# Spline tables with rows of five kernel pairs, and row gathers written out, in a four-layer graph network

## The chip, the cores and the metric

The kernel runs on one core of a Trainium2 chip. The metric is the time of one execution on the device in microseconds (us), as the median of several runs. One execution was also recorded by the hardware profiler; the rows below are of that one.

## The reference, cut to what matters

A graph with 3,125 nodes and 100,000 edges goes through four layers. Each computes a layer norm and ReLU of the nodes' 32 features, a message per edge, a sum of the messages per node, and adds the result. The change lies mainly in layer 1, a spline convolution over a 5 x 5 x 5 grid of kernels:

```python
def spline_basis(pseudo):                      # [E, 3] in [0, 1]
    pos = pseudo * (KS - 1)                    # KS = 5
    i0 = jnp.clip(jnp.floor(pos), 0, KS - 2).astype(jnp.int32)
    frac = pos - i0
    basis = jnp.prod(jnp.where(combos[None] == 1, frac[:, None, :], 1.0 - frac[:, None, :]), axis=-1)
    idx = jnp.sum((i0[:, None, :] + combos[None]) * strides, axis=-1)   # strides 25, 5, 1
    return (basis, idx)                        # 8 corners per edge

def spline_conv(x, row, col, basis, idx, W, b):
    z = jnp.einsum('ni,kio->nko', x, W).reshape(N * K, Fout)            # K = 125
    gathered = z[col[:, None] * K + idx]
    msg = jnp.einsum('es,eso->eo', basis, gathered)
    out = jax.ops.segment_sum(msg, row, num_segments=N)
    ...
h = elu(spline_conv(ones, row, col, basis, idx, stn1_w, stn1_b))
h = elu(spline_conv(h, row, col, basis, idx, stn2_w, stn2_b))           # 64 features, "2" below
t = elu(h @ stn3_w + stn3_b) @ stn4_w + stn4_b
basis2, idx2 = spline_basis(clip(pseudo + t[col] - t[row], 0, 1))
out = spline_conv(x, row, col, basis2, idx2, conv_w, conv_b)            # 32 features, "3" below
```

Layers 0, 2 and 3 compute other messages per edge (an equivariant product, nine grid kernels, a weighted mean); each also needs rows of one of the edge's nodes.

## The kernel before

The edges are sorted by node into 816 tiles of 128 edges, an edge per SBUF partition. The phases run one after the other, each in a block of programs for the five engines. Ahead of them all stand 800 scatters on POOL (line 254) that write the sorted edge records to DRAM, written out without a loop.

**Tables.** `table_block` builds, for each of the spline convolutions 2 and 3, a table in DRAM: for every node all kernels applied to its features. The nodes go in 25 tiles of 125. Per tile PE multiplies the node features, split into bf16 parts and stacked (`hst`), with the stacked kernels (`wst`). A chunk is a slice of the 25 kernels of one first grid coordinate k0, in one PSUM bank of five; it takes three matmuls over 128 rows for 64 features, and two, over 128 and over 64 rows, for 32. ACT and DVE take the chunks in turn and copy each to one or two places in `zst` (lines 1045 to 1059): a table row holds the pair of kernels (k0, k0+1), so the inner k0 are copied twice. A row index is k0 * 25 + i1 * 5 + i2, with 4 * 25 = 100 rows per node. SP stores `zst` in four quarters per tile, one for each k0 of a pair, in DMAs of 112 and 13 partitions (line 1022); a quarter waits for its chunks, and ACT and DVE wait for the store of the quarter that they overwrite.

**Gathers.** `local_phase` (phases e2 and e3 for the spline tables, e5 for layer 3) and `edge_phase` (e0 for layer 0, e4 for layer 2) fetch the edges' rows by indirect DMAs on POOL, 128 rows each. They go in groups of G tiles: 4 in e2, 8 elsewhere. Three row buffers in `local_phase`, two in `edge_phase`. POOL runs a loop over rounds; since the address of the indices has to be fixed, it first copies the group's indices to a small window (lines 688 and 528), waits for its own copy, and then issues the gathers from there:

```python
gp.tensor_copy(win[:, x, :], idx[:, bass.ds((3 * i + x) * G, G)]).then_inc(s["window"], 1)
gp.wait_ge(s["window"], 3 * i + (x + 1))
gp.nop(nofuse=True)
```

The first groups of each phase stand ahead of the loop. Before a buffer is filled again POOL waits for the message that was made of it (in e5 for its scatter). A gathered row of e2 and e3 is seven consecutive table rows: the four pairs of an edge's eight corners lie at offsets 0, 1, 5 and 6, and rows 2 to 4 are not read. DVE makes a one-hot matrix of the edges' nodes (line 708), waits for the rows, multiplies by the eight weights (line 956), adds in three steps (lines 961, 963), and PE adds the messages up per node (line 725). In e4 DVE multiplies (line 1463) and reduces (line 1466); in e0 the message is a longer chain on DVE with matmuls between (lines 1265, 1296, 1300).

The indices are computed on DVE: `spline_weights` (lines 436 to 462, once before the first convolution and once after layer 0) and `add_node` (line 1104) for the spline tables, `idx1s` and `idx1d` (lines 391, 392) once for the others.

Of the kernel before, what the change touches and what calls it, by code (L numbers as in the profile page):

```python
# [36 lines left out]
KR = 100  # L37
# [16 lines left out]
def build(nc, A, out):  # L54
    with ExitStack() as ctx:
# [11 lines left out]
        z2_tab = dram("z2_tab", (N * KR, 128))  # L67
        z3_tab = dram("z3_tab", (N * KR, 64))
# [14 lines left out]
        idx1s = sb("idx1s", [EP, TE], I32)  # L83
        idx1d = sb("idx1d", [EP, TE], I32)
# [351 lines left out]
        def spline_weights(v, s, base, pseudo, with_node, spline_tmp):  # L436
# [20 lines left out]
            done(v.scalar_tensor_tensor(kn, i0[:, :, 0], 5.0, i0[:, :, 1], ALU.mult, ALU.add))  # L457
            done(v.scalar_tensor_tensor(kn, kn, 5.0, i0[:, :, 2], ALU.mult, ALU.add))
            if with_node:
                done(v.scalar_tensor_tensor(kn, dstf, float(KR), kn, ALU.mult, ALU.add))  # L460
# [33 lines left out]
        def edge_phase(name, G, on_act, on_act_s, gathers, F, extra, quad, rest, more):  # L494
# [9 lines left out]
            rows, wins = {}, {}  # L504
            for key, table, idx, ng, run in gathers:
                rows[key] = carve(EP, [2, G * ng, run])
                wins[key] = carve(EP, [2, G * ng], I32)
                for x in range(2):
                    s[f"{key}{x}"] = sem(f"{name}_{key}{x}")
# [13 lines left out]
            with nc.Block() as block:  # L523
                @block.gpsimd
                def _(gp):
                    def gather(x, i):
                        for key, table, idx, ng, run in gathers:
                            o = gp.tensor_copy(wins[key][:, x, :], idx[:, bass.ds((2 * i + x) * (G * ng), G * ng)])
                        o.then_inc(s["window"], 1)
                        gp.wait_ge(s["window"], 2 * i + (x + 1))  # L530
                        gp.nop(nofuse=True)
                        for key, table, idx, ng, run in gathers:
                            for k in range(G * ng):
                                gp.indirect_dma_start(rows[key][:, x, k, :], None, table, bass.IndirectOffsetOnAxis(  # L534
                                    ap=wins[key][:, x, k:k + 1], axis=0)).then_inc(s[f"{key}{x}"], 16)

                    for x in range(2):
                        gather(x, 0)
                    with gp.Fori(1, PAIRS) as i:
                        for x in range(2):  # L540
                            gp.wait_ge(s[f"message{x}"], i)
                            gather(x, i)
# [127 lines left out]
        def local_phase(name, G, table, idx, run, F, message):  # L670
# [5 lines left out]
            win = carve(EP, [3, G], I32)  # L676
# [7 lines left out]
            with nc.Block() as block:  # L684
                @block.gpsimd
                def _(gp):
                    def gather(x, i):
                        gp.tensor_copy(win[:, x, :], idx[:, bass.ds((3 * i + x) * G, G)]).then_inc(s["window"], 1)  # L688
                        gp.wait_ge(s["window"], 3 * i + (x + 1))
                        gp.nop(nofuse=True)  # L690
# [4 lines left out]
                    for x in range(3):  # L695
                        gather(x, 0)
                    with gp.Fori(1, ROUNDS) as i:
                        for x in range(3):
                            gp.wait_ge(s[f"message{x}"] if message else s[f"scattered{x}"], i if message else i + 1)
                            gather(x, i)  # L700
# [243 lines left out]
        def spline_conv(env):  # L944


            s, F, G, msg, rows = env["s"], env["F"], env["G"], env["msg"], env["rows"]
            prods = carve(EP, [3, G, 8, F])
# [687 lines left out]
```

## Time and profile before

| | |
|---|---|
| median of 3 runs | 10,600.96 us (10,589.98 to 10,609.73) |
| the profiled execution | 10,605.86 us |
| its span, first to last instruction | 10,604.1 us |
| mean granted TensorE clock | 0.732 |
| busy share: PE, DVE, ACT, POOL | 50%, 57%, 26%, 61% |
| moved by software DMA queues | 716.76 MB |
| moved by hardware DMA queues | 286.17 MB |

Shares of busy time are means over phases with different limits. The phases follow each other in the span, so each can be read by itself: who is busy there, and who waits for whom. POOL is busy with an indirect DMA while it writes the descriptors; the transfer itself comes after. A weight load (PEld) can lie beside a matmul (PE). The clock is given as a share of 2.4 GHz; 0.50 is the lower level, 1.2 GHz.

### The profile page before, as it was taken

Reading aid. Unit: us, or ns where it says so; the run is one execution under the profiler, and the core shown is the slowest. Engines: PE = TensorE matmul, PEld = TensorE weight load, DVE = VectorE, ACT = ScalarE, POOL = GpSimd, SP = SyncE. Lnnn points to the kernel's source line nnn. Section 1 sums busy time; section 2 is a strip of 40 time slices with the busy share of each in tenths; the row PEclk is TensorE's granted clock in tenths of the full one; section 3 lists DMA queues with packets and bytes.
Section 4 is the critical chain, followed back from the end, with each engine's and each line's share of the span. In section 5 each row is a group of like instructions: output and inputs, shape, how many; then the busy total and the mean of one; then the engine's idle time right before and its main releaser. Section 6 shows DMA issues by size and latency. Waiting matters only on the chain. (4 is left out here: it accounts for less than half of the span.)

```text
span 10604.1 us, 89427 instructions
## 1 busy us (share of the span) xinstructions
PE 5288.8 (50%) x22501; PEld 3170.4 (30%) x22502; DVE 6086.1 (57%) x8911; ACT 2764.9 (26%) x6710; POOL 6416.6 (61%) x6424
## 2 busy tenths in 40 slices
PE   5000035662222228888888877423335777743333
PEld 3000034442222214444444442222222333322222
DVE  5000077336777768888888874444547888831111
ACT  0000001330000006666666653100004565520000
POOL 3777700006777747777777740577756777757775
PEclk9999997785555557777878775555557999965555
DMA  1000000898888841111111116655553333320001
GB/s 30 4 4 4 4 16 8 262 307 266 270 266 264 267 122 18 18 19 18 18 18 18 18 10 212 200 157 157 157 127 86 91 90 89 90 29 12 13 12 11
DMA packets 341243, 1003.34 MB, mean 95 GB/s; under 512 B 156160, under 2 KB 191918, under 8 KB 328451
## 3 DMA queue, kind: packets, MB, share of 16 engines
q0 software_dynamic: 260608, 716.76, 26.0%
q1 hardware_dynamic: 80598, 286.17, 8.5%
q8 instruction: 13, 0.21, 0.0%
q14 instruction: 24, 0.19, 0.0%
HBM read 748.90 MB, written 252.76 MB: 94 GB/s over the span
## 5 line engine op out<-in xcount | busy, mean ns | idle before, releaser
L645 PE MATMUL ps<-work 128*128 128x391 bf16 x11424 | 2254.4, 362 | 411.6 <-DVE work L564 329.4
L725 PE MATMUL ps<-work 128*64 128x125 f32 (+2 forms) x4896 | 1104.9, 415 | 2656.0 <-DVE work L963 1863.7
L692 POOL DMA_INDIRECT work<-z_tab,work x1632 | 1828.3, 1120 | 665.6 <-issue 427.2
L725 PEld LDWEIGHTS ps<-work 128*64 128x64 f32 (+2 forms) x4896 | 859.8, 190 | 2902.7 <-issue 2818.9
L645 PEld LDWEIGHTS ps<-work 128*128 128x128 bf16 x11424 | 1203.5, 107 | 1517.2 <-issue 609.9
L606 ACT ACTIVATE work<-work 128x96 bf16<-128x96 bf16 x4488 | 1211.4, 359 | 118.1 <-DVE work L571 114.7
L956 DVE TENSOR_TENSOR work<-work,basis 128x1024 f32<-128x1024 f32 x612 | 723.7, 1224 | 882.5 <-DMA work<-z_tab,work 882.5
L534 POOL DMA_INDIRECT work<-zl_tab,work x816 | 1000.8, 1226 | 308.0 <-issue 230.9
L254 POOL DMA_INDIRECT rec_tab<-basis,idx1s x800 | 949.3, 1187 | 361.4 <-issue 243.5
L534 POOL DMA_INDIRECT work<-h_tab,work x816 | 806.3, 988 | 318.8 <-issue 241.2
L692 POOL DMA_INDIRECT work<-y_tab,work x816 | 812.9, 996 | 306.6 <-issue 229.7
L708 DVE TENSOR_TENSOR work<-iota_n,recs 128x500 f32<-128x500 f32 (+1 forms) x408 | 382.1, 937 | 1042.6 <-PE ps L725 988.6
L1265 PE MATMUL ps<-work 65*128 65x384 f32 x1632 | 832.6, 672 | 287.7 <-DVE work L1300 284.4
L688 POOL COPY work<-idxz 128x4 int32 (+3 forms) x306 | 95.5, 312 | 1402.7 <-ACTq L684 1401.2
L534 POOL DMA_INDIRECT work<-t_tab,work x816 | 788.8, 967 | 248.7 <-issue 247.1
L1040 PE MATMUL ps<-work,nodeT 128*125 128x448 bf16 (+1 forms) x1500 | 576.7, 467 | 372.8 <-ACT work L1063 283.9
L391 DVE CAST idx1s<-recs 128x816 int32<-128x816 f32 x1 | 0.9, 907 | 1131.8 <-DMA recs<-rec_tab 1131.8
L961 DVE TENSOR_TENSOR work<-work 128x1024 f32<-128x1024 f32 x612 | 586.5, 958 | 21.0
L1265 PEld LDWEIGHTS ps<-work 65*128 65x128 f32 x1632 | 402.0, 255 | 627.6 <-DVE work L1300 388.2
L1086 DVE COPY work<-ps 125x384 f32<-125x384 f32 x600 | 304.5, 553 | 492.1 <-DMA z_tab<-work 267.3
L378 PE MATMUL ps<-ident,recs 128*102 128x128 f32 x8 | 2.0, 426 | 1135.0 <-DMA recs<-rec_tab 1135.0
L1300 DVE TENSOR_TENSOR work<-ps,work 128x384 f32<-128x384 f32 x816 | 520.8, 680 | 0.0
(284 smaller groups left out, 7020.7 us busy)
## 6 DMA issues: line engine op xcount, KB each, us to landing
z_tab<-work SPq DMA_DIRECT2D x100, 1400.0 KB
z_tab<-work SPq DMA_DIRECT2D x100, 700.0 KB
work<-z_tab,work POOLq DMA_INDIRECT x1632, 4.7
work<-ew_tab SPq DMA_DIRECT2D x102, 256.0 KB
z_tab<-work SPq DMA_DIRECT2D x100, 162.5 KB
work<-h_tab,work POOLq DMA_INDIRECT x816, 2.4
work<-t_tab,work POOLq DMA_INDIRECT x816
work<-zl_tab,work POOLq DMA_INDIRECT x816, 2.9
```

Of the source, the lines that this page charges most:

```text
L254: gp.indirect_dma_start(rec_tab, bass.IndirectOffsetOnAxis(ap=idx1s[0:P, t:t + 1], axis=0), rec[:, t, :], None).then_inc(moved, 16)
L534: gp.indirect_dma_start(rows[key][:, x, k, :], None, table, bass.IndirectOffsetOnAxis(ap=wins[key][:, x, k:k + 1], axis=0)).then_inc(s[f"{ ...
L606: o = a.activation(stat[:, x, 0:3, k, C * q:C * q + C], part[:, x, :, k, :][:, :, 0:C], ACT.Copy, scale=quad4[:, x, k, q:q + 1])
L645: mm = pe.matmul(ps[:, 2 * u + h, 0:HW], w, ohr[:, x, k, h * HW:(h + 1) * HW], start=False, stop=False, skip_group_check=True)
L692: gp.indirect_dma_start(rows[:, x, k, :], None, table, bass.IndirectOffsetOnAxis(ap=win[:, x, k:k + 1], axis=0)).then_inc(s[f"rows{x}"], 16)
L708: v.tensor_tensor(local[:, x], bc(iota_n[:, None, :], [EP, G, P]), bc(srcl[:, bass.ds(g * G, G)][:, :, None], [EP, G, P]), ALU.is_equal).t ...
L725: mm = pe.matmul(flat[0:F, bass.ds(to[k], P)], out_of(x, k), local[:, x, k, :], start=False, stop=False, skip_group_check=True)
L956: o = v.tensor_tensor(prod[:, :, 4 * d1:4 * d1 + 4], rows[:, x, :, 10 * F * d1:10 * F * d1 + 4 * F].rearrange("p g (k f) -> p g k f", k=4) ...
L961: v.tensor_tensor(prod[:, :, 0:half], prod[:, :, 0:half], prod[:, :, half:2 * half], ALU.add).then_inc(s["products"], 1)
L1040: mm = pe.matmul(ps[0:P, c % BANKS, 0:(b - a) * F], hst[n][0:K, bass.ds(j * P, P)], wst[0:K, side[n], (25 * k0 + a) * F:(25 * k0 + b) * F] ...
L1265: mm = pe.matmul(ps[0:EP, 4 + k % 4, 0:384], hid[:, x, k * EP:(k + 1) * EP], w2mix, start=True, stop=True, skip_group_check=True)
L1300: o = v.tensor_tensor(prod2[:, k], bc(rad[:, t, 256:384].rearrange("p (r c) -> p r c", c=8)[:, :, None, :], [EP, 16, 3, 8]), bc(f1[:, k].r ...
```

## The change

The spline tables get 120 rows per node. The last grid coordinate i2 is cut into two halves of three columns, 0 to 2 and 2 to 4, column 2 standing in both. A row index is k0 * 30 + half * 15 + i1 * 3 + m. The pairs of an edge's corners now lie at offsets 0, 1, 3 and 4 of one half, so a gathered row is five table rows. In both tables a chunk is five kernels of one (k0, i1), 25 chunks per tile instead of 20 (64 features) and 10 (32 features), and a copy writes two times three columns. `spline_weights` computes the new index in two more DVE instructions. The larger `zst` takes the place of the third part of `hst`, which moves to the indices of the other layers, now one tensor `idx1`; these are copied again after e2.

The gathers of all five phases are written out, with the address of each gather's indices in the code; the windows, their copies and the loops on POOL are gone.

```diff
-KR = 100
+KH = 120
...
-            done(v.scalar_tensor_tensor(kn, i0[:, :, 0], 5.0, i0[:, :, 1], ALU.mult, ALU.add))
-            done(v.scalar_tensor_tensor(kn, kn, 5.0, i0[:, :, 2], ALU.mult, ALU.add))
+            done(v.scalar_tensor_tensor(kn, i0[:, :, 0], 10.0, i0[:, :, 1], ALU.mult, ALU.add))
+            done(v.scalar_tensor_tensor(kn, kn, 3.0, i0[:, :, 2], ALU.mult, ALU.add))
+            done(v.tensor_scalar(pos[:, :, 0], i0[:, :, 2], 2.0, 13.0, ALU.is_ge, ALU.mult))
+            done(v.tensor_tensor(kn, kn, pos[:, :, 0], ALU.add))
...
-                    def gather(x, i):
-                        for key, table, idx, ng, run in gathers:
-                            o = gp.tensor_copy(wins[key][:, x, :], idx[:, bass.ds((2 * i + x) * (G * ng), G * ng)])
-                        o.then_inc(s["window"], 1)
-                        gp.wait_ge(s["window"], 2 * i + (x + 1))
-                        gp.nop(nofuse=True)
+                    for g in range(TE // G):
+                        x = g % 2
+                        if g >= 2:
+                            gp.wait_ge(s[f"message{x}"], g // 2)
...
                             for k in range(G * ng):
+                                here = g * G * ng + k
                                 gp.indirect_dma_start(rows[key][:, x, k, :], None, table, bass.IndirectOffsetOnAxis(
-                                    ap=wins[key][:, x, k:k + 1], axis=0)).then_inc(s[f"{key}{x}"], 16)
+                                    ap=idx[:, here:here + 1], axis=0)).then_inc(s[f"{key}{x}"], 16)
...
+                    free = "message" if message else "scattered"
+                    for g in range(TE // G):
+                        x = g % 3
+                        if g >= 3:
+                            gp.wait_ge(s[f"{free}{x}"], g // 3 + (0 if message else 1))
                         for k in range(G):
-                            gp.indirect_dma_start(rows[:, x, k, :], None, table, bass.IndirectOffsetOnAxis(ap=win[:, x, k:k + 1], axis=0)
-                                                  ).then_inc(s[f"rows{x}"], 16)
+                            gp.indirect_dma_start(rows[:, x, k, :], None, table, bass.IndirectOffsetOnAxis(
+                                ap=idx[:, g * G + k:g * G + k + 1], axis=0)).then_inc(s[f"rows{x}"], 16)
...
-            cuts = [0, 7, 13, 19, 25] if F == 64 else [0, 13, 25]
+            cuts = [0, 5, 10, 15, 20, 25]
...
-            hst = [home[:, u] for u in range(2)] + [carve(128, [NP4], BF16) for _ in passes[2:]]
+            hst = [home[:, 0], home[:, 1], idx1[:, :].bitcast(BF16)[:, 0:NP4]][0:len(passes)]
             zst_at = at[0]
-            zst = carve(P, [100, W])
+            zst = carve(P, [4 * ROWS, W])
...
+                        def home(k, side):
+                            return zst[:, ROWS * k:ROWS * k + ROWS, side * F:side * F + F].rearrange(
+                                "p (h i m) f -> p h i m f", h=2, i=5)[:, :, a // 5]
                         if k0 > 0:
-                            o = copy(zst[:, 25 * (k0 - 1) + a:25 * (k0 - 1) + b, F:2 * F], src)
+                            o = copy(home(k0 - 1, 1), src)
                         if k0 < 4:
-                            o = copy(zst[:, 25 * k0 + a:25 * k0 + b, 0:F], src)
+                            o = copy(home(k0, 0), src)
...
-        local_phase("e2", 4, z2_tab, idxz, 7 * 128, 64, spline_conv)
+        local_phase("e2", 4, z2_tab, idxz, 5 * 128, 64, spline_conv)
...
+                v.tensor_copy(idx1s, recs[:, :, 0])
+                v.tensor_copy(idx1d, dstf)
...
-        local_phase("e3", 8, z3_tab, idxz, 7 * 64, 32, spline_conv)
+        local_phase("e3", 8, z3_tab, idxz, 5 * 64, 32, spline_conv)
```

On POOL, in e2, one group in the loop of before is a wait for the message, the copy of the indices, a register step and four gathers (shape: partitions x elements of one gather's target):

```order
L688 ISA [waits local_message0]
L688 COPY work<-idxz 128x4
L689 REGISTER_ALU
L692 DMA work<-z_tab,work 128x896 [waits local_window]
L692 DMA work<-z_tab,work 128x896 x3
L688 ISA [waits local_message1]
L688 COPY work<-idxz 128x4
```

After the change the same stretch is gathers alone, the first of each group with the wait for the message:

```order
L685 DMA work<-z_tab,idxz 128x640 x12
L685 DMA work<-z_tab,idxz 128x640 [waits local_message0]
L685 DMA work<-z_tab,idxz 128x640 x3
L685 DMA work<-z_tab,idxz 128x640 [waits local_message1]
L685 DMA work<-z_tab,idxz 128x640 x3
```

The copy, the register step and the wait for the window are gone; the wait for the message has moved onto the first gather, and a gather's target shrinks from 896 to 640 elements.

On PE, in the build of the table with 32 features, chunks of before are two matmuls of 416 or of 384 columns, with a wait for the copy that frees the PSUM bank:

```order
L1040 MATMUL ps<-work,nodeT 125x416 [waits table_out_v]
L1040 MATMUL ps<-work,nodeT 125x416
L1037 REGISTER_ALU
L1040 MATMUL ps<-work,nodeT 125x384 [waits table_out_a]
L1040 MATMUL ps<-work,nodeT 125x384
```

After:

```order
L1032 REGISTER_ALU
L1035 MATMUL ps<-work,nodeT 125x160 [waits table_out_a]
L1035 MATMUL ps<-work,nodeT 125x160
L1032 REGISTER_ALU
L1035 MATMUL ps<-work,nodeT 125x160 [waits table_out_v]
L1035 MATMUL ps<-work,nodeT 125x160
```

Each chunk still is two matmuls and a wait, but with 160 columns, and there are 25 in a tile where there were 10.

## Rows read from the trace of the kernel before

**Rows 1.** The page: busy tenths in 40 equal slices of the span.

```profile
POOL 3777700006777747777777740577756777757775
...
DMA  1000000898888841111111116655553333320001
```

**Rows 2.** Busy time of each engine by stretch (z2, e2, e0, z3, e3, e4, e5).

```profile
core 0: us, PE busy (x) PEld busy (x) DVE busy (x) ACT busy (x) POOL busy (x), PEclk, DMA share, GB/s
1881.00:2420.00 539.00, 351.37 (x1500) 241.94 (x1500) 199.91 (x400) 178.47 (x400) 0.00 (x0) 0.81 0.92 297
2420.00:3822.00 1402.00, 392.51 (x1625) 311.71 (x1625) 1079.26 (x1216) 0.00 (x0) 1043.88 (x1020) 0.50 0.83 266
3937.00:6264.00 2327.00, 2041.02 (x7944) 1081.99 (x7943) 2053.43 (x3918) 1531.52 (x3469) 1686.35 (x1835) 0.79 0.12 18
6439.00:6715.00 276.00, 265.14 (x509) 90.56 (x509) 105.79 (x201) 95.61 (x201) 5.32 (x6) 0.51 0.84 292
6715.00:7898.00 1183.00, 348.98 (x1603) 263.80 (x1604) 590.13 (x606) 0.00 (x0) 874.42 (x913) 0.57 0.58 157
8005.00:9336.00 1331.00, 940.16 (x4754) 485.54 (x4753) 1113.87 (x1594) 775.85 (x2380) 1021.46 (x918) 0.89 0.34 90
9402.00:10543.00 1141.00, 357.50 (x1625) 276.16 (x1625) 122.26 (x102) 0.00 (x0) 833.08 (x918) 0.57 0.11 12
```

**Rows 3.** Waits of POOL in the span: us in total, times, longest us.

```profile
POOL work L692 <- POOL work L688: 315.3, 408, 0.9
...
POOL work L534 <- POOL work L528: 154.8, 204, 0.8
...
POOL work L528 <- DVE work L1324: 72.2, 53, 2.1
```

**Rows 4.** Waits in e0 (same columns).

```profile
DVE work L1288 <- DMA work<-h_tab,work: 14.5, 2, 12.6
```

**Rows 5.** Waits in z2.

```profile
ACT work L1063 <- DMA z_tab<-work: 301.1, 86, 5.7
```

**Rows 6.** Waits in z3.

```profile
ACT work L1063 <- PE ps L1040: 165.8, 125, 1.7
```

**Rows 7.** Groups by line: busy us, mean ns of one, then idle time before.

```profile
L254 POOL DMA_INDIRECT rec_tab<-basis,idx1s x800 | 949.3, 1187 | 361.4 <-issue 243.5 <-DVE idx1s L354 117.9
...
L688 POOL COPY work<-idxz 128x4 int32 (+3 forms) x306 | 95.5, 312 | 1402.7 <-ACTq L684 1401.2
...
L528 POOL COPY work<-idx1s 128x8 int32 (+1 forms) x204 | 49.9, 245 | 296.0 <-POOLq L1171 115.1 <-SPq L523 108.1 <-DVE work L1324 72.2
...
L688 POOL COPY work<-idx1d 128x8 int32 (+1 forms) x102 | 20.3, 199 | 68.4 <-ACTq L684 68.0
...
L457 DVE SCALAR_TENSOR_TENSOR work<-work 128x816 f32<-128x816 f32 x2 | 2.5, 1234 | 0.1
```

**Rows 8.** Timeline of POOL in e2's second group: start us, us, instruction, idle before.

```profile
2428.55 0.95 POOL L692 DMA_INDIRECT work<-z_tab,work  x1 [0.30 <-issue]
2429.80 0.95 POOL L692 DMA_INDIRECT work<-z_tab,work  x1 [0.30 <-issue]
```

**Rows 9.** Timeline of POOL in e4, at the start of a group.

```profile
8510.84 0.20 POOL L528 COPY work<-idx1s 128x8 int32 x1
8511.79 0.96 POOL L534 DMA_INDIRECT work<-zl_tab,work  x1 [0.76 <-POOL work L528]
8513.06 3.22 POOL L534 DMA_INDIRECT work<-zl_tab,work  x1 [0.30 <-issue]
```

**Rows 10.** Timeline of DVE at the same place.

```profile
8512.90 2.56 DVE L1463 TENSOR_TENSOR work<-work,basis 128x2304 f32<-128x2304 f32 x1 [2.00 <-DMA work<-zl_tab,work]
```

**Rows 11.** Busy time in 50 us of z3 (columns of rows 2).

```profile
6550.00:6600.00 50.00, 50.00 (x97) 17.16 (x96) 19.90 (x38) 17.97 (x39) 0.00 (x0) 0.50 0.89 308
```

**Rows 12.** Groups in z3, shapes apart: the weight loads of 128 rows.

```profile
L1040 PEld LDWEIGHTS ps<-work,nodeT 128*125 x250 | 44.9, 179 | 174.5 <-issue 174.5
```

**Rows 13.** Timeline of PE in z2, at the lower clock level.

```profile
2313.50 0.52 PE L1040 MATMUL ps<-work 128*125 128x384 bf16 x1
2313.82 0.84 PE L1040 MATMUL ps<-work,nodeT 128*125 128x384 bf16 x2
```

More of the change, by code:

```diff
@@ L66, in build @@
         h0_tab = dram("h0_tab", (N, C + 3))
-        z2_tab = dram("z2_tab", (N * KR, 128))
-        z3_tab = dram("z3_tab", (N * KR, 64))
+        z2_tab = dram("z2_tab", (N * KH, 128))
+        z3_tab = dram("z3_tab", (N * KH, 64))
         t_tab = dram("t_tab", (N, 3))
@@ L82, in build @@
         idxz = sb("idxz", [EP, TE], I32)
-        idx1s = sb("idx1s", [EP, TE], I32)
-        idx1d = sb("idx1d", [EP, TE], I32)
+        idx1 = sb("idx1", [EP, 2 * TE], I32)
+        idx1s, idx1d = idx1[:, 0:TE], idx1[:, TE:2 * TE]
         basis = sb("basis", [EP, TE * 9])
@@ L503, in edge_phase @@
             s = dict(edge_sems)
-            rows, wins = {}, {}
+            rows = {}
             for key, table, idx, ng, run in gathers:
                 rows[key] = carve(EP, [2, G * ng, run])
-                wins[key] = carve(EP, [2, G * ng], I32)
                 for x in range(2):
@@ L686, in _ @@
                 def _(gp):
[L687 to L690, printed above, removed]
-                        for k in range(G):
-                            gp.indirect_dma_start(rows[:, x, k, :], None, table, bass.IndirectOffsetOnAxis(ap=win[:, x, k:k + 1], axis=0)
-                                                  ).then_inc(s[f"rows{x}"], 16)
[L695 to L700, printed above, removed]
+                    free = "message" if message else "scattered"
[3 more added lines that the diff above has]
+                            gp.wait_ge(s[f"{free}{x}"], g // 3 + (0 if message else 1))
+                        for k in range(G):
+                            gp.indirect_dma_start(rows[:, x, k, :], None, table, bass.IndirectOffsetOnAxis(
+                                ap=idx[:, g * G + k:g * G + k + 1], axis=0)).then_inc(s[f"rows{x}"], 16)
                 @block.vector
@@ L947, in spline_conv @@
             s, F, G, msg, rows = env["s"], env["F"], env["G"], env["msg"], env["rows"]
+            line = 2 * F * 3
             prods = carve(EP, [3, G, 8, F])
@@ L955, in message @@
                 for d1 in range(2):
-                    o = v.tensor_tensor(prod[:, :, 4 * d1:4 * d1 + 4], rows[:, x, :, 10 * F * d1:10 * F * d1 + 4 * F].rearrange(
+                    o = v.tensor_tensor(prod[:, :, 4 * d1:4 * d1 + 4], rows[:, x, :, line * d1:line * d1 + 4 * F].rearrange(
                         "p g (k f) -> p g k f", k=4), bc(weights[:, :, 4 * d1:4 * d1 + 4, None], [EP, G, 4, F]), ALU.mult)
@@ L976, in table_block, with copies @@
             W = 2 * F
+            ROWS = 30
+            def copies(e, c):
+                return sum(1 for k in range(c) if k % 2 == e)
+            each = [copies(e, per) for e in range(2)]
             BANKS = 5
@@ L1016, in _ @@
                             for e in range(2):
-                                sp.wait_ge(s[outs[e]], j * (per // 2) + (3 + (h + 2) * (len(cuts) - 1) // 2))
-                            sp.nop(nofuse=True)
-                            rows = slice(25 * h, 25 * h + 25)
+                                sp.wait_ge(s[outs[e]], j * each[e] + (3 + copies(e, (h + 2) * (len(cuts) - 1))))
+                                sp.nop(nofuse=True)
+                            rows = slice(ROWS * h, ROWS * h + ROWS)
                             for first, many in ((0, 112), (112, P - 112)):
@@ L1035, in _ @@
                         for c, (k0, a, b) in enumerate(chunks):
-                            pe.wait_ge(s[outs[(c - BANKS) % 2]], j * (per // 2) + ((c - BANKS) // 2 + 4))
+                            held = (c - BANKS) % per
+                            e = held % 2
+                            pe.wait_ge(s[outs[e]], j * each[e] + (copies(e, held) + 4 - (each[e] if c < BANKS else 0)))
                             for n, p in enumerate(passes):
```

14 lines of the change are left out of this document (4 added, 10 removed).

## The prediction

> **What bounds the kernel now.** I read the page's slices first [rows 1]. POOL is busy for most of the span; the DMA engines are near full in slices 8 to 14 only, and half busy in 25 to 30. So the span falls into stages with different limits, and a change that touches nearly all of them has to be priced stage by stage. The view of busy time by stretch [rows 2] does that. In its order the stretches are: the build of the first spline table (z2), its gathers (e2), layer 0's edges (e0), the build of the second table (z3), its gathers (e3), and the gathers of layers 2 and 3 (e4, e5).
>
> In e2, e3, e4 and e5 POOL is what is late. Its waits are almost all its own: the gap between two instructions, and the wait for its own copy of the indices [rows 3]. It never waits there for a message, while DVE is idle for a quarter of e2 and 90% of e5 [rows 2]. In e0 it is the other way round: POOL stood 53 times for DVE's message [rows 3], and DVE waited only twice, 14.5 us in all, for a gathered row [rows 4]. So e0 is set by DVE with PE, and a faster POOL buys nothing there. In z2 the engines that copy out of PSUM wait for the store of the table: 301.1 us on ACT alone, with the DMA engines at 0.92 [rows 2, 5]. In z3 the same ACT waits for PE [rows 6], which has no idle time [rows 11].
>
> **The gathers written out: -380 us.** Each group of gathers now starts with a copy of its indices, a semaphore wait and a register step. The copies take 0.312 us (e2, e3; 306 groups), 0.245 (e4; the row mixes in e0's, so at most that) and 0.199 (e5) [rows 7]. The wait behind a copy is 315.3/408 = 0.773 us, in e4 154.8/204 = 0.759 [rows 3]. What takes their place is the ordinary gap between two gathers, 0.30 us [rows 8]. So the gain is 306 x (0.312 + 0.773 - 0.30) = 240, 102 x (0.245 + 0.759 - 0.30) = 72 and 102 x (0.199 + 0.773 - 0.30) = 69, in all 381, say -380. All of it lies on the path, since POOL is the late engine. The gather itself I leave at 0.95 us: the first three groups of e2 stand outside the loop already, and their gathers take that [rows 8]. The wait for the message stays, now ahead of a group's first gather. Behind it on POOL stand all later gathers, and DVE waits for those; but POOL does not wait for messages in these stretches now. With e2's groups at about 6.2 us, three buffers give 18.6 us, against 6.2 for issuing, some 4 for landing (twice e4's 2.06, [rows 9, 10]) and 5.3 of DVE (1079.26/204, [rows 2]); e4's two buffers give about 24 against 12 for issuing, 2 for landing and some 7 for the message.
>
> **Holds: 0, between -60 and +340.** A gather of POOL that starts while certain DVE instructions run stretches. In e4 one starts 0.16 us into the multiply of line 1463 and takes 3.22 us, until 0.82 us after the multiply's end [rows 9, 10]. POOL's busy time less its copies and 0.95 us per gather leaves about 276 us of such holds in e2 and e3 together, 221 in e4 and 38 in e5 [rows 2, 7, 8]. Taking 0.65 us out of a group's start shifts POOL against DVE. In e4 that can be worked out: the last gather of a group ends at 8510.84, the multiply starts 2.06 us later [rows 9, 10]. Written out, gathers start 0.30, 1.56 and 2.82 us after that end, so the second has begun before the multiply and the third is held, for 2.06 + 2.56 + 0.82 - 2.82 - 0.95 = 1.67 us where the second now loses 2.27: 102 x 0.6 = -61. In e2 DVE's share of the stretch grows from 77% to about 87%; holds in that ratio, with the share of e3, are +45. I take these as cancelling. The upper end is the rival below.
>
> The Trainium skill ("SBUF — State Buffer", section "Who interferes with whom") says that a DVE instruction with two SBUF inputs and a GpSimd instruction that reads SBUF exclude each other, and that whichever issues second blocks. The held gather agrees; that DVE is held by POOL's copies no row shows, and it is a rival below.
>
> **Shorter rows: 0 by themselves.** A gather of e2 moves 128 x 2,560 bytes in place of 3,584, of e3 half of each. But neither stretch is limited by bytes: the DMA engines stand at 0.83 and 0.58 [rows 2]. A row that lands earlier is used earlier only at the ends of a phase. DVE's work on a row (eight products, three additions) is the same.
>
> **The z2 build: +107 us, between +13 and +183.** A node's table goes from 100 to 120 rows of 512 bytes, the whole from 3,125 x 51,200 = 160 MB to 192 MB. It is limited by the stores [rows 5], at 297 GB/s [rows 2]: 539 x 1.2 = 647, so +108, less a start of some us that does not grow. The ends are z3's rate scaled to full engines, 292/0.84 = 348 GB/s, and e2's 266. I take the rate of the stretch itself: same queue, same shape of store. The copies (40 of 384 elements per tile instead of 32 of 384 to 448) and PE (75 matmuls of 320 columns instead of 60 of 400 on average) hide behind 25.6 us of stores per tile, where DVE and ACT are busy 8 and PE 14 [rows 2]; without that cover the copies would cost some 2 us per tile, 50 in all.
>
> **The z3 build: +136 us, between +47 and +249.** Here PE is late. A chunk is two matmuls, one over 128 rows and one over 64; 97 of them fill 50.00 us, 0.515 each, at a granted clock of 0.50, which is the 1.2 GHz level [rows 11]. The mean chunk of 400 columns streams in 400/1.2 GHz = 0.333 us; the other 0.182 is about one weight load, 0.179 [rows 12]. In z2, where all loads have 128 rows, the load is hidden: at the same level starts are 0.32 us apart for 384 columns [rows 13]. The change keeps the columns and goes from 10 chunks to 25 per tile, so from 500 loads to 1,250. At 160 columns a matmul costs 0.133 + 0.182 = 0.315, and 1,250 x 0.315 - 500 x 0.515 = 394 - 258 = +136. The lower end is PE hidden behind the stores, 96 MB at z2's 297 GB/s, 323 us for 276; the upper one adds another pause of a load's length per chunk, 625 x 0.18 = 113. I take the middle because the stretch shows its load exposed on every matmul. The clock I leave at 0.50, since PE was never idle here and it did not rise.
>
> The Trainium skill speaks the other way in "TensorE: Matmul & The Clock Gate", "Back-to-back issue gap": pairs of weight load and matmul pipeline, with 131 ns between matmuls of 512 columns. By that, as an estimate, PE would need at most 1,250 x 0.131 = 164 us, and z3 would fall to its stores, the first rival. Rows 13 agree with it; rows 11 and 12, those of z3, do not.
>
> **Small work: +7.** Two more DVE instructions in each of the two calculations of spline weights and two index copies after e2, each at most 1.24 us [rows 7], on a DVE chain with nothing beside it.
>
> **Sum.** -380 + 0 + 107 + 136 + 7 = -130. The profiled execution took 10,605.9 us (span 10,604.1 and 1.8 around it), 4.9 above the median of 10,601; so against the median 10,471, say 10,470.
>
> **Rivals.**
> 1. z3 is hidden: weight loads pipeline at 160 columns, or the clock goes to 2.4 GHz. Then +47 instead of +136, 10,380. For it: z2's hidden loads. Against: z3's own rows.
> 2. DVE's instructions in e0 are freed as well, because POOL's copies go. Its 204 copies of 0.245 us [rows 7] would be -50, 10,420. Against: DVE's waits there are named otherwise.
> 3. Slower: the holds take the gain back. In e2 they could grow from about 1 us per group to 2 (two gathers held by two products of 1.2 us), +210; in e3 and e5 by half a microsecond to one per group, +115; e4 stays at the top of a 2.56 us multiply, +15: +340, 10,810. For it: POOL and DVE run in fixed step, so a bad phase repeats in every group. Against: half of the present phases are bad ones already. It decides from 130 us, a quarter more than the present 535.
> 4. The written-out code itself is slow: the one long run of it now, line 254's scatters, takes 1.187 us each, 0.24 more than a gather [rows 7]. On 4 x 816 gathers +793, and e0 would become POOL-bound at 1,632 x 1.49 = 2,435 for 2,327, +108: 11,370. Against: those write to DRAM, and e2's written-out head takes 0.95 [rows 8]. It decides from 0.04 us per gather.
>
> **How the numbers follow.** Forecast 0.62, rival 1 0.12, rival 2 0.06, rival 3 0.13, rival 4 0.05, other 0.02. About 0.2% (21 us) is what a measurement of this kernel tells from no change. The forecast, rivals 1 and 2 and the mild part of 3 (0.03) are faster by more: 0.83. Same 0.06, from 3 at its middle; slower 0.11. The forecast alone spans 10,400 to 10,540 (holds and store rate). The range goes down past rival 1 with a favourable phase and up to where rival 3 begins to cost: 10,350 to 10,580.
>
> **What would show it.** In the profile after: no POOL copies, gaps of 0.30 us at every group; e2 near 1,260 us, e3 1,115, e4 1,210, e5 1,070, e0 unchanged at 2,327; z2 near 646 with ACT still waiting for stores; z3 near 412 with PE without idle time and loads of 0.18 us between matmuls. The forecast is wrong if z3 waits for stores instead, if gathers that are not held take more than 0.95 us, if a group's holds exceed one multiply, or if POOL begins to wait for messages.

## The result, and the profile after

The changed kernel takes 10,419.69 us (median of 4 runs, 10,405.9 to 10,428.44), the kernel before 10,602.97 (4 runs): a ratio of 0.9827, 95% interval 0.981 to 0.9844, so 183 us or 1.7% faster. The forecast was 10,470. The profiled execution after has a span of 10,425.4 us, 178.7 less than before.

On the page the slices show the same stages as [rows 1]; in e2, slices 11 to 14, the DMA engines are at 7 where they were at 8.

```profile
POOL 3777710001777747666666650077774777757775
...
DMA  1000000698777741111111113744443333320001
```

Busy time by stretch (z2, e2, e0, z3, e3, e4, e5; columns of rows 2):

```profile
1886.00:2555.00 669.00, 388.14 (x1875) 324.63 (x1875) 246.21 (x500) 212.69 (x500) 0.00 (x0) 0.75 0.91 287
2556.00:3765.00 1209.00, 390.69 (x1619) 310.92 (x1620) 1076.90 (x1213) 0.00 (x0) 958.37 (x816) 0.50 0.74 220
3886.00:6203.00 2317.00, 2042.64 (x7930) 1080.99 (x7929) 2053.95 (x3909) 1531.56 (x3469) 1557.00 (x1632) 0.79 0.12 18
6383.00:6790.00 407.00, 402.43 (x1250) 223.10 (x1250) 160.31 (x500) 146.24 (x501) 0.00 (x0) 0.50 0.72 236
6792.00:7916.00 1124.00, 352.48 (x1609) 265.70 (x1608) 590.40 (x607) 0.00 (x0) 874.80 (x816) 0.59 0.43 118
8024.00:9244.00 1220.00, 848.78 (x4750) 454.24 (x4749) 1109.42 (x1590) 774.78 (x2377) 955.85 (x816) 0.97 0.37 98
9311.00:10367.00 1056.00, 356.04 (x1624) 275.30 (x1623) 122.94 (x102) 0.00 (x0) 806.81 (x816) 0.54 0.11 13
```

The waits of POOL in the whole span. The copies' waits of rows 3 are gone, and POOL waits for a message in e0 alone (line 1326), but for one wait of 0.5 us in e2; the 0.30 us of 2,444 gaps is what is left between gathers of e2, e3 and e5.

```profile
POOL work L685 <- issue: 744.7, 2444, 0.3
POOL work L534 <- issue: 733.0, 2352, 2.5
POOL work L534 <- DVE work L1326: 289.3, 94, 3.4
```

The waits in z2, which answer to rows 5, and in z3, to rows 6:

```profile
ACT work L1063 <- DMA z_tab<-work: 354.7, 83, 9.2
...
ACT work L1063 <- PE ps L1035: 257.0, 325, 1.3
```

Fifty us of z3, to set against rows 11, and its weight loads, against rows 12. TensorE has no idle time, is at 1.2 GHz, and starts 157 matmuls of 160 columns: 0.319 us each, where 0.315 was predicted.

```profile
6550.00:6600.00 50.00, 50.00 (x157) 27.76 (x156) 20.24 (x64) 18.16 (x63) 0.00 (x0) 0.50 0.70 230
...
L1035 PEld LDWEIGHTS ps<-work,nodeT 128*125 x625 | 111.9, 179 | 179.5 <-issue 90.4
L1035 PEld LDWEIGHTS ps<-work,nodeT 64*125 x625 | 111.2, 178 | 90.1
```

POOL in e4 from the last gather of a group on, and then DVE at that place (rows 9 and 10 show it before):

```profile
8500.02 1.03 POOL L534 DMA_INDIRECT work<-zl_tab,idx  x1 [0.30 <-issue]
8501.36 0.97 POOL L534 DMA_INDIRECT work<-zl_tab,idx  x1 [0.31 <-issue]
8502.63 0.95 POOL L534 DMA_INDIRECT work<-zl_tab,idx  x1 [0.30 <-issue]
8503.88 2.75 POOL L534 DMA_INDIRECT work<-zl_tab,idx  x1 [0.30 <-issue]
...
8503.26 2.56 DVE L1465 TENSOR_TENSOR work<-work,basis 128x2304 f32<-128x2304 f32 x1 [0.88 <-DMA work<-zl_tab,idx]
```

The group's last gather ends at 8501.05. The gather at 8502.63 is the second behind it and escapes; the third is held until 0.81 us after the multiply's end.

All stages side by side, with the two experiments that do one half of the change each. z2 and z3 go from their first matmul to the first gather behind them, the others from the first gather's start to the last one's end, all from the traces.

| us | before | after | gathers written out only | new tables only |
|---|---|---|---|---|
| z2 | 540 | 671 | 548 | 661 |
| e2 | 1,400 | 1,207 | 1,199 | 1,345 |
| e0 | 2,325 | 2,317 | 2,328 | 2,319 |
| z3 | 269 | 409 | 269 | 409 |
| e3 | 1,188 | 1,123 | 1,163 | 1,250 |
| e4 | 1,329 | 1,219 | 1,216 | 1,330 |
| e5 | 1,139 | 1,055 | 1,045 | 1,137 |
| all else | 2,413 | 2,425 | 2,427 | 2,415 |
| span | 10,604 | 10,425 | 10,195 | 10,866 |

For the gathers the trace splits a stage's time in three: 816 gathers of 0.944 us (one that nothing holds), what the held ones (those stretched beside a VectorE operation) take beyond that, and what stands between gathers, copies of indices included.

| e2 / e3 / e4 / e5, us | before | after | gathers only | tables only |
|---|---|---|---|---|
| between gathers | 432 / 329 / 328 / 326 | 249 / 248 / 263 / 248 | 249 / 248 / 263 / 248 | 431 / 329 / 328 / 326 |
| held | 199 / 89 / 231 / 43 | 188 / 104 / 186 / 37 | 180 / 144 / 182 / 27 | 144 / 151 / 231 / 41 |

### The profile page after: what moved, and what is told of

The parts are those of the page before. It is cut to its first block and busy times, and to the rows that moved or that the text cites. A ratio compares the mean times of both kernels' runs of the same rounds, so it can differ in the third digit from the quotient of the medians.

```text
span 10425.4 us, 90860 instructions
## 1 busy us (share of the span) xinstructions
PE 5378.6 (52%) x23626; PEld 3355.4 (32%) x23627; DVE 6194.1 (59%) x9317; ACT 2850.3 (27%) x7110; POOL 6104.6 (59%) x5710
## 5 line engine op out<-in xcount | busy, mean ns | idle before, releaser
L685 POOL DMA_INDIRECT work<-z_tab,idxz x1632 | 1833.2, 1123 | 2175.0 <-ACTq L676 1678.2
L534 POOL DMA_INDIRECT work<-zl_tab,idx x816 | 955.9, 1171 | 371.4 <-issue 262.9
L254 POOL DMA_INDIRECT rec_tab<-basis,idx x800 | 949.2, 1187 | 361.5 <-issue 243.5
L534 POOL DMA_INDIRECT work<-h_tab,idx x816 | 783.5, 960 | 633.1 <-DVE work L1326 289.3
L1035 PE MATMUL ps<-work,nodeT 128*125 128x320 bf16 (+1 forms) x2500 | 760.8, 388 | 464.8 <-DVE work L1086 198.8
L685 POOL DMA_INDIRECT work<-y_tab,idx x816 | 806.8, 989 | 316.7 <-issue 248.4
L534 POOL DMA_INDIRECT work<-t_tab,idx x816 | 773.5, 948 | 248.7 <-issue 248.7
L1086 DVE COPY work<-ps 125x384 f32<-125x384 f32 (+1 forms) x1000 | 406.5, 453 | 658.1 <-DMA z_tab<-work 353.4
L1035 PEld LDWEIGHTS ps<-work,nodeT 128*125 x2500 | 436.2, 179 | 696.6 <-DVE work L1086 217.2
L1063 ACT ACTIVATE work<-ps 125x384 f32<-125x384 f32 (+1 forms) x1000 | 358.9, 413 | 695.7 <-DMA z_tab<-work 354.7
```

The costliest lines, as they stand in the source:

```text
L254: gp.indirect_dma_start(rec_tab, bass.IndirectOffsetOnAxis(ap=idx1s[0:P, t:t + 1], axis=0), rec[:, t, :], None).then_inc(moved, 16)
L1035: mm = pe.matmul(ps[0:P, c % BANKS, 0:(b - a) * F], hst[n][0:K, bass.ds(j * P, P)], wst[0:K, side[n], (25 * k0 + a) * F:(25 * k0 + b) * F] ...
L1086: copy = lambda o, i: v.tensor_copy(o, i)
```

## The experiments

### The two halves apart

Only the gathers written out, with the old tables:

```diff
-KH = 120
+KR = 100
...
-            cuts = [0, 5, 10, 15, 20, 25]
+            cuts = [0, 7, 13, 19, 25] if F == 64 else [0, 13, 25]
...
-        local_phase("e2", 4, z2_tab, idxz, 5 * 128, 64, spline_conv)
+        local_phase("e2", 4, z2_tab, idxz, 7 * 128, 64, spline_conv)
```

> The kernel before with the row gathers written out and nothing else: tables of 100 rows per node, rows of seven kernel pairs, the old table builds. Theory of the case (the written-out gathers carry all of the gain, shorter rows carry none, the new tables only cost): the gathers of e2, e3, e4 and e5 take what they took in the changed kernel (1,207, 1,123, 1,219 and 1,055 us), the builds z2 and z3 what they took before (540 and 269): span 10,604 - 461 = about 10,145 us, which is below both kernels. Rival, longer rows fill the DMA engines once the gathers come closer: e2 moves 220 GB/s x 1,209 us x 7/5 = 372 MB; at the 297 GB/s that z2 reached before, that takes 1,255 us, so e2 at 1,255 or more and the span at 10,190 or more. Rival, the shorter rows did the work: e2 and e3 stay near 1,400 and 1,188, and the span is 10,604 - 110 - 84 = 10,410.

Only the new tables, with the loops of before on POOL:

```diff
-                    for g in range(TE // G):
...
+                        gp.tensor_copy(win[:, x, :], idx[:, bass.ds((3 * i + x) * G, G)]).then_inc(s["window"], 1)
+                        gp.wait_ge(s["window"], 3 * i + (x + 1))
+                        gp.nop(nofuse=True)
...
+                    with gp.Fori(1, ROUNDS) as i:
```

> The changed kernel with the gather loops of before put back (window copies, register waits), so the new tables and the shorter rows alone. Theory of the case: e2 and e3 stay at 1,400 and 1,188 us, e4 and e5 at 1,329 and 1,139, z2 is 671, z3 409: span 10,604 + 130 + 140 + about 13 between the stages = about 10,890 us, slower than before by 2.7%. Rival, shorter rows shorten the gathers by themselves: e2 and e3 fall by up to the 258 us that they lost in the changed kernel, span down to 10,630.

The gathers alone took 10,188.43 us, a ratio to before of 0.9599 (0.9583 to 0.9615); the tables alone 10,879.35, a ratio of 1.0254 (1.0237 to 1.0271). So all of the gain is in the one half, 409 us of span, and the other half gives more than half of it back. First e2, e3 and e4 with the gathers only, then e2 and e3 with the tables only:

```profile
2431.00:3630.00 1199.00, 390.03 (x1616) 310.13 (x1615) 1069.61 (x1210) 0.00 (x0) 950.15 (x816) 0.50 0.90 310
...
6528.00:7691.00 1163.00, 352.73 (x1608) 264.76 (x1606) 589.70 (x604) 0.00 (x0) 914.41 (x816) 0.58 0.59 160
7801.00:9017.00 1216.00, 841.92 (x4743) 451.36 (x4743) 1108.53 (x1588) 774.80 (x2377) 952.36 (x816) 0.97 0.37 99
```

```profile
2544.00:3890.00 1346.00, 391.31 (x1624) 311.75 (x1622) 1079.14 (x1216) 0.00 (x0) 987.91 (x1019) 0.50 0.68 198
...
6914.00:8165.00 1251.00, 354.35 (x1614) 266.04 (x1613) 591.75 (x607) 0.00 (x0) 941.46 (x917) 0.56 0.39 106
```

The first run ended at 10,195 us of span and not at 10,145, close to the rival's 10,190, but not for the rival's reason: e2 took 1,199, not 1,255, and moved 310 GB/s. Rows of seven cost e2 nothing. Against the sum stood 40 us of holds in e3 (144 for 104), 12 us in e0, 8 in z2 and 14 outside the stages; e2, e4 and e5 gave 21 of them back. The rows' length moves holds between e2 and e3: shorter rows took 55 us of them from e2 and gave e3 62 with the loops, +8 and -40 without. The two stages together: +7 and -32. The times tell what moved: in e3 of the kernel before 92 gathers end some 0.8 us after a multiply's end, held for 25 us in all, and with the tables only 101, held for 89. So what a shorter row is worth by itself cannot be told apart here from where POOL and DVE happen to meet.

### The copy of the indices, without the loop

```diff
+                        gp.tensor_copy(win[:, x, :], idx[:, g * G:g * G + G]).then_inc(s["window"], 1)
+                        gp.wait_ge(s["window"], g + 1)
+                        gp.nop(nofuse=True)
                         for k in range(G):
-                                ap=idx[:, g * G + k:g * G + k + 1], axis=0)).then_inc(s[f"rows{x}"], 16)
+                                ap=win[:, x, k:k + 1], axis=0)).then_inc(s[f"rows{x}"], 16)
```

> The changed kernel, written out as it is, but with the copy of each group's indices to a window and the wait for it put back ahead of the gathers of each group; no loop and no register comes back. Theory (the copy and its wait are the cost, the loop's own instructions little): between the gathers of e2, e3, e4 and e5 GpSimd stands 431, 329, 328 and 327 us in the kernel before and 249, 248, 263 and 248 in the changed one; this kernel goes back to before's figures less about 14 us each (the seven stalls of 2 us that only the loops had), so the span to 10,425 + 406 - 56 = about 10,775 us, up or down by what the holds change. Rival, the loop's instructions (sums of registers, branches, waits against a register) make most of it: the span stays under 10,550.

It took 10,882.56 us, as much as the tables with their loops. Between its gathers stand 431, 329, 329 and 327 us, the figures of before. The waits of its POOL for the copy, and one group of e2:

```profile
POOL work L694 <- POOL work L690: 310.6, 402, 0.9
...
3003.93 0.36 POOL L690 COPY work<-idxz 128x4 int32<-128x4 int32 x1
3005.07 1.21 POOL L694 DMA_INDIRECT work<-z_tab,work  x1 [0.78 <-POOL work L690]
```

So the copies with the waits behind them bring the whole cost back; the loops' registers and branches cost nothing that can be seen. A detail of the expectation fell: seven stalls of about 2 us per stage, 13 to 16 us in all, came back with the copies although no loop did, and in e4 seven of them stand in the changed kernel too. What they wait for the trace doesn't name. The run is 105 us over the expected 10,775: the stalls (56) and holds, which rose by 55 as in the run with the tables alone.

### z3: which weight loads are exposed

Three kernels leave the table as it is and change what TensorE sees. Chunks of 15 and 10 kernels in place of five of 5:

```diff
-            cuts = [0, 5, 10, 15, 20, 25]
+            cuts = [0, 5, 10, 15, 20, 25] if F == 64 else [0, 15, 25]
...
-                        src = ps[0:P, c % BANKS, 0:(b - a) * F]
+                        for i1 in range(a // 5, b // 5):
+                            src = ps[0:P, c % BANKS, (5 * i1 - a) * F:(5 * i1 - a + 5) * F]
```

> The changed kernel with z3's chunks of 15 and 10 kernels in place of five of 5: 500 matmuls of 480 and 320 columns in place of 1,250 of 160, the same copies and stores. Theory of the case, TensorE bounds z3 with a weight load exposed before each matmul: TensorE then needs 500 x 0.5155 us (the mean of before's z3) = 258 us, and the stores decide: 236 GB/s x 407 us = 96 MB, at 288 to 308 GB/s 312 to 334 us. z3 falls from 409 to about 325, the span from 10,425 to about 10,340. Rival, the copies or the stores already bind at 409: z3 stays within 10 us of 409 and the span at 10,425.

The second pass filled with zeros to 128 rows:

```diff
-                                K = len(p) * F
+                                K = 128
...
+                    else:
+                        v.memset(hst[1][64:128, :], 0.0)
+                        v.memset(wst[64:128, 1, :], 0.0)
```

> The changed kernel with the second pass of z3 filled up with zero rows, so that both passes contract over 128 rows in place of 128 and 64; the number of matmuls (1,250 of 160 columns) stays. If the load is exposed because matmuls of 128 and of 64 rows alternate, it hides here as in z2: 0.3195 - 0.179 = 0.14 us per matmul, 175 us of TensorE, the stores decide and z3 is 312 to 334 us, the span about 10,340. If it is exposed because a matmul of 160 columns is too short to hide it, z3 stays at 0.3195 us per matmul, 409 us, and the span at 10,425.

The passes of every second chunk in turned order:

```diff
+                            if F == 32 and c % 2:
+                                pe.nop(nofuse=True)
+                            turn = [(n, p) for n, p in enumerate(passes)]
+                            if F == 32 and c % 2:
+                                turn.reverse()
-                            for n, p in enumerate(passes):
+                            for n, p in turn:
...
```

> The changed kernel with z3's two passes in turned order in every second chunk, so that PE sees 128, 64, 64, 128 rows in place of 128, 64, 128, 64; nothing else. If the load is exposed where the number of rows changes between two matmuls, half of the loads hide: (0.3195 + 0.14)/2 = 0.23 us per matmul, 288 us of PE, and the stores decide at about 315 us, as with the padded pass: span about 10,325. If every load next to a pass of 64 rows is exposed, three in four stay: 0.275 x 1,250 = 344 us, span about 10,360; if the order has no effect, 409 us and 10,425.

They took 10,314.7 us (ratio to before 0.9718, 0.9702 to 0.9734), and in one run each 10,311.1 and 10,330.0; z3 took 319, 312 and 313 us in place of 409. The stretch z3 with wide chunks; z3 with the padded pass, a burst of its matmuls, and its longest wait; and TensorE's timeline in the turned order:

```profile
6374.00:6692.00 318.00, 264.92 (x500) 89.31 (x500) 115.19 (x400) 144.62 (x600) 0.00 (x0) 0.50 0.91 302
```

```profile
6374.00:6685.00 311.00, 184.46 (x1250) 156.47 (x1249) 145.51 (x500) 134.66 (x500) 0.00 (x0) 0.60 0.92 309
...
6500.00:6502.76 2.76, 2.75 (x20) 2.59 (x20) 0.83 (x3) 1.32 (x4) 0.00 (x0) 0.56 0.91 292
...
ACT work L1063 <- DMA z_tab<-work: 139.3, 82, 3.9
```

```profile
6499.74 10.59 PE L1040 MATMUL ps<-work,nodeT 128*125 128x160 bf16 x45
```

With 128 rows throughout, 20 matmuls take 2.75 us, 0.14 each, and over all of z3 it is 0.148 (184.46 us for 1,250): the loads hide, and ACT waits mostly for stores, no longer for PE. (The granted clock is 0.56 in that burst and 0.60 over z3, for 0.50; that alone would make 0.319 no less than 0.26.) In the turned order 45 take 10.59 us, 0.235 each: half of the loads hide, as "the load is exposed where the number of rows changes" has it (0.23), and not three exposed of four (0.275). So a load hides beside matmuls of 160 columns too; the alternation of 128 and 64 rows exposes it.

### z2: stores or copies

```diff
-                        if k0 > 0:
+                        if k0 > 0 and (F == 32 or k0 == 4):
```

> The changed kernel with 15 of the 40 copies per tile of z2 left out (the second place of the middle columns' kernels), so that part of the layer-1 table is not written afresh and the result is not the reference's. Its stores keep their size. Theory of the case, the stores bound z2 at about 288 GB/s: z2 stays within 10 us of 671. Rival, the copies on ScalarE and VectorE with their waits bound it: z2 falls below 620.

This kernel leaves out 15 of the 40 copies per tile, so its table is not the reference's. z2 took 674.5 us, and the two copying engines waited longer for the stores, here DVE (353.4 us in the changed kernel); ACT's busy time fell from 212.69 to 144.11 without effect:

```profile
1883.00:2557.00 674.00, 390.65 (x1875) 325.49 (x1875) 154.04 (x300) 144.11 (x325) 0.00 (x0) 0.74 0.92 285
...
DVE work L1086 <- DMA z_tab<-work: 442.5, 90, 8.6
```

The stores bound z2, and the copies do not. In the eight traces that build the whole new table z2 lies between 648 and 675 us, mean 663; in five with the old table between 539 and 548, mean 543.

### The holds

The multiply of e4 left out, so that layer 2 sums unweighted rows and its result is not the reference's; and then its weights read from PSUM:

```diff
-                v.tensor_tensor(prod, rows[:, x].rearrange("p g (k f) -> p (g k) f", k=9), bc(weights[:, :, None], [EP, G * 9, C]),
-                                ALU.mult).then_inc(s["products"], 1)
-                v.wait_ge(s["products"], g + 1)
-                v.tensor_reduce(msg[:, x], prod.rearrange("p (g k) f -> p g f k", k=9), AX.X, ALU.add).then_inc(s[f"message{x}"], 1)
+                v.tensor_reduce(msg[:, x], rows[:, x].rearrange("p g (k f) -> p g f k", k=9), AX.X, ALU.add).then_inc(s[f"message{x}"], 1)
```

> The changed kernel with e4's multiply by the nine weights left out, so that the nine kernels' rows are summed unweighted: the nodes' features of layer 2 are not the reference's. Theory of the case (a gather that starts behind this multiply's start is held until it ends): e4's gathers cost 186 us more than 816 x 0.944, one hold of about 1.8 us in each of 102 groups, nearly all from this line; without it e4 falls from 1,219 to 1,035 to 1,050 us, unless the next two-input operation of VectorE takes its place. Rival, the third gather of a group is long for a reason of its own (its rows, its place in the queue): e4 stays at 1,219.

```diff
+            def weights_to_psum(a, x, i):
+                a.activation(ps[0:EP, 2 + x, 0:G * 9], basis9[:, bass.ds((2 * i + x) * G, G), :].rearrange("p g k -> p (g k)"),
+                             ACT.Copy).then_inc(s[f"radial{x}"], 1)
...
-                v.tensor_tensor(prod, rows[:, x].rearrange("p g (k f) -> p (g k) f", k=9), bc(weights[:, :, None], [EP, G * 9, C]),
+                                bc(ps[0:EP, 2 + x, 0:G * 9][:, :, None], [EP, G * 9, C]), ALU.mult)
```

> The changed kernel with e4's nine weights of each group copied to PSUM by ScalarE one group ahead, so that the multiply reads its rows from SBUF and its weights from PSUM; the result is the same. Theory (only an operation of VectorE that reads two inputs from SBUF holds a gather): e4 falls from 1,219 to about 1,045 us and the span from 10,425 to about 10,250. Rival, any long operation of VectorE on the gathered rows holds the next gather: e4 stays at 1,219 and the span at 10,425.

e4 took 1,084 and 1,139 us in place of 1,219, the kernels 10,270.7 and 10,337.7 in one run each. The group of e4's gathers without the multiply, then with the weights in PSUM, and there a stretch of POOL and the multiply beside it:

```profile
L534 POOL DMA_INDIRECT work<-zl_tab,idx x816 | 820.5, 1005 | 373.6 <-issue 263.3 <-SPq L524 110.3
```

```profile
L534 POOL DMA_INDIRECT work<-zl_tab,idx x816 | 811.5, 994 | 437.5 <-issue 231.0 <-SPq L524 110.1 <-DVE work L1472 96.4
...
8506.20 0.95 POOL L534 DMA_INDIRECT work<-zl_tab,idx  x1 [0.30 <-issue]
8507.46 0.95 POOL L534 DMA_INDIRECT work<-zl_tab,idx  x1 [0.30 <-issue]
...
8505.16 2.55 DVE L1469 TENSOR_TENSOR work<-work,ps 128x2304 f32<-128x2304 f32 x1
```

With the weights in PSUM a gather that starts 1.04 us into the multiply takes 0.95 us, not 2.75, and the holds of e4 fall from 186 to 41 us. The multiply is as long as before, 2.55 us, so what holds a gather is not its length but its second input in SBUF. Both runs missed their 1,045: without the multiply gathers were still held for 50 us in all (by their times, mostly beside the smaller two-input operations; that was not tried by itself), and with PSUM POOL waited 96 us for messages, DVE's 11.2 us per group having become the bound.

### A version that goes further

The written-out gathers with the old tables, and the weights of e4 in PSUM:

> The kernel before with the gathers written out (old tables, rows of seven pairs) and e4's weights read from PSUM. Theory, the two gains add: e4 1,139 us in place of 1,216, bounded by VectorE's 11.2 us per group, everything else as in the kernel that was only written out (10,195 us of span): about 10,115 us of span. Rival, e4's gain depends on the new tables' state of the kernel: 10,195.

Two of e4's eight one-hot rows per group on ScalarE (`edge_phase("e4", 8, 2, 5, ...)`):

> The same with two of e4's eight one-hot rows per group made by ScalarE in place of one. If VectorE bounds e4 now (11.2 us per group, one one-hot row is 0.36 us of it), e4 falls by 102 x 0.36 = 37 us to about 1,102 and the span to about 10,080. Rival, ScalarE's chain (0.42 + 0.40 + 2 x 1.78 + 5.41 + 0.21 = 10.0 us per group, with its waits) takes over: e4 stays at 1,139 or grows.

The weights of e2 and e3 in PSUM as well:

```diff
+                        def put(x, i):
+                            a.activation(ps[0:EP, 7, 8 * G * x:8 * G * x + 8 * G],
+                                         basis8[:, bass.ds((3 * i + x) * G, G), :].rearrange("p g k -> p (g k)"), ACT.Copy
+                                         ).then_inc(s[f"weights{x}"], 1)
...
-                weights = basis8[:, bass.ds(g * G, G), :]
+                weights = ps[0:EP, 7, 8 * G * x:8 * G * x + 8 * G].rearrange("p (g k) -> p g k", k=8)
+                v.wait_ge(s[f"weights{x}"], i + 1)
```

> The kernel of the run before (old tables, gathers written out, e4's weights in PSUM, two one-hot rows on ScalarE) with the eight weights of each group of e2 and e3 also copied to PSUM by ScalarE, after the message of the group before. Theory (the multiplies of line 943 make most of the holds there, 178 us in e2 and 141 in e3): e2 falls from 1,197 towards the 816 x 1.25 = 1,020 us of free gathers but not under VectorE's own 1,080 or so, e3 from 1,159 to about 1,060; span from 10,086 to about 9,890 to 9,930. Rival, the additions and the one-hot compare, which still read two inputs from SBUF, hold as many gathers: span 10,086; or VectorE's wait for the copy makes it the bound: slower.

They took 10,113.76 us (ratio to before 0.9539, 0.9523 to 0.9555), 10,087.53 in one run, and 9,899.11 (0.9351, 0.9335 to 0.9366). With the second one-hot row on ScalarE e4 fell from 1,134 to 1,098 us, and POOL's wait for messages there from 88 us to under 1. That wait in the first two of these kernels; the last kernel in e2 and e3, and DVE's wait for gathered rows in e2:

```profile
POOL work L532 <- DVE work L1454: 88.3, 85, 1.2
...
POOL work L532 <- DVE work L1454: 0.7, 1, 0.7
```

```profile
2418.00:3526.00 1108.00, 390.44 (x1618) 310.50 (x1617) 1064.14 (x1213) 40.58 (x202) 856.88 (x816) 0.50 0.95 336
6412.00:7500.00 1088.00, 353.54 (x1609) 265.03 (x1607) 591.83 (x604) 22.76 (x100) 838.75 (x816) 0.58 0.62 171
...
DVE work L960 <- DMA work<-z_tab,idxz: 12.8, 10, 6.4
```

The holds fell to 87 and 68 us; e3 stayed 27 us above the expected 1,060: by their times, 97 gathers are still held beside its additions (line 965), for 65 of those 68 us, and no run moved an operand of the additions. In e2 DVE is busy for 1,064 of 1,108 us, so the next limit there is DVE.

## Why the prediction was right or wrong

The span fell by 179 us where the sum said 130. By its terms:

- **The gathers written out, -380: -407 measured** between the gathers (-183, -80, -65, -78 for e2, e3, e4, e5). The mechanism held: the copies and their waits are gone, all of it was on POOL's path, and the experiment with the copy put back gives it all away again. What was off is the size for e2, 160 for 183: the 0.312 us of [rows 7] mixes e2's copies, 0.37 us each (75.16 us for 204), with e3's shorter ones (204 x 0.056 = 11), and the seven stalls (13 us less their ordinary gaps) were not in it. In e3 the two errors cancel, and e5's 78 for 69 are the stalls again. In e4 65 came for 72, mostly since its copies took 0.20 us (20.74 us for 102) and not the 0.245 of a row that mixes in e0's; its stalls stayed, so nothing came back there.
- **Holds, 0: -47** in e2 to e5. e4 went as worked out, the third gather in place of the second: -45 for -61. Of e2 and e3 the sum expected +45 and got -11 and +15; e5 gave -6. That size was a scaling by DVE's share, and the four kernels of the table show that there is no such rule: e3 goes from 89 to 151 with rows of another length alone. The range, -60 to +340, held it; for e2 and e3 that was luck, as their size rested on the scaling.
- **Shorter rows, 0:** +7 and -32 us in the two comparisons, both through holds. No limit by bytes appeared even at 310 GB/s.
- **z2, +107: +131** in this trace, +120 between the means of eight and of five. Right in its cause, the stores, and in the cover for the copies; what was off is the rate, taken as 297 GB/s where this run had 287.
- **z3, +136: +140.** Right in mechanism and size. The turned and the padded passes show the cause that was argued from z2's hidden loads. With all loads hidden PE was busy for 184.46 us, more than the 164 us at most of the estimate that stands beside this term. The Trainium skill ("TensorE: Matmul & The Clock Gate", "The mechanism") says that a weight load overlaps matmuls in flight only where their row groups differ, and that a load into a background weight buffer is pulled ahead as well. The first of these does not fit the measurement, as loads and matmuls on the same 128 rows went at 0.14 us per matmul, and rows of 128 and 64 in turn at 0.319; whether such a buffer took the hidden loads no run here shows.
- **Small work, +7: +12** for all that lies outside the stages.

The differences add up: -26 (gaps), -47 (holds), -9 (e0), +24 (z2), +4 (z3), +5 = -49. That the total came this close is in part luck: the misses of z2 and of the first two terms have opposite signs.

Of the rivals, the first (z3 hidden) did not happen, but is what a padded or turned pass brings. The second (DVE freed in e0) fell: e0 was 2,317 here and 2,328 with the gathers written out alone, for 2,325. It was priced too low, at 50 us from a row that mixes e0's copies with e4's; in e0's own stretch the copies of line 528 took 91.37 us (203 of them). The third (growing holds) went the other way, though holds do move by 60 us per stage. The fourth fell: written-out gathers take 0.95 us where nothing holds them.

The Trainium skill ("SBUF — State Buffer", "Who interferes with whom") puts the contention on a VectorE instruction with two SBUF inputs; the runs with one input in PSUM agree, 0.95 us for 2.75.

## What to carry to other kernels

An index copy with a wait on its own engine ahead of a few indirect DMAs cost 0.6 to 0.9 us per group, on the engine that was late: fixed addresses in written-out code removed all of it. When a change has two halves, price and run them apart; here one was worth 409 us of span and the other cost 262. Look for gathers held by two-input operations of VectorE before shortening rows: small operands moved to PSUM, with one more one-hot row on ScalarE, took 10,188 to 9,899 us, and what the shorter rows brought, +7 and -32 us, came through holds alone.

## What was not expected of the hardware

- A gather of POOL beside a VectorE multiply took 2.75 us with both inputs in SBUF, 0.95 with one in PSUM; the multiply took 2.56 and 2.55.
- Exposed weight loads came from the change between 128 and 64 rows, not from short matmuls: 0.319 us per matmul of 160 columns in strict alternation, 0.235 at half of the changes, 0.14 to 0.15 with none.
- Gathers of 3,584 bytes per row moved 310 GB/s, later 336, more than the 285 to 309 of the table builds that waited for their stores.
- Holds moved by some 60 us per stage with new tables and shorter rows alone: e2 lost 55 us of them and e3 gained 62, though what stands between their gathers took as long as before (431 and 329 us). That this comes from where the two engines' periods meet is argued, not shown by a run of its own.
